# Gating steps, weight-load order and the place of a matrix in a fused attention and mixture-of-experts kernel

**Profiler page.** How to read it: one execution, slowest core, us unless ns; L and a number is a source line. 1 busy time by engine, 2 the same in 40 slices (tenths; PEclk the granted TensorE clock), 3 DMA queues, 4 the chain that set the end, 5 groups by cost and what they waited for, 6 DMA issues and landing times.

```text
span 1069.2 us, 16841 instructions; the slowest of 8 cores (1055.8 to 1069.2 us)
## 1 busy us (share of the span) xinstructions
PE 995.1 (93%) x6283; PEld 409.9 (38%) x6283; DVE 348.2 (33%) x554; ACT 381.5 (36%) x472; POOL 220.0 (21%) x244
## 2 busy tenths in 40 slices
PE   5677679959999999999999999999999999999996
PEld 2332233424333443344333443344334433344442
DVE  5943611306121341125221611153212511162221
ACT  3757825100435215530545035512453055401110
POOL 4420410311311131212211231122021132111111
PEclk7999879979999999999999999999999999999999
DMA  9699798999799879967999979977999899698821
GB/s 260 193 248 233 119 183 151 136 200 175 166 238 153 167 178 185 163 128 184 189 224 186 149 169 189 176 112 184 211 195 181 172 154 190 129 192 171 206 75 61
DMA packets 79127, 186.38 MB, mean 174 GB/s; under 512 B 7583, under 2 KB 7839, under 8 KB 79007
## 3 DMA queue, kind: packets, MB, share of 16 engines
q0 software_dynamic: 65024, 146.72, 76.6%
q1 hardware_dynamic: 14016, 38.50, 11.2%
HBM read 250.44 MB, written 38.86 MB: 271 GB/s over the span
## 4 chain that ended last, share of the span: by engine, by line
PE 81%; DMA 11%; SPq 3%; DVE 1%; POOL 1%; issue 1%; ACT 0%; POOLq 0%; DVEq 0%; ACTq 0%
PE psum L805 41%; PE psum L838 21%; DMA y<-s_ring 6%; PE psum L688 5%; PE psum L702 5%; DMA s_ring<-wexp 3%; PE psum L815 2%; PE psum L795 2%; SPq L344 2%; PE psum L713 2%; PE psum L853 1%; SPq L345 1%; DMA s_moe<-xn_rows,s_lst 1%; DVE s_yg L1224 1%; PE psum L715 1%
## 5 line engine op out<-in xcount | busy, mean ns | idle before, releaser
L805 PE MATMUL psum<-s_xT,s_ring 128*128 128x512 bf16 x2048 | 462.7, 380 | 0.8 <-DVE s_xT L1307 0.8
L1487 ACT ACTIVATE s_Eb<-psum 128x1024 bf16<-128x1024 f32 x256 | 248.3, 1025 | 162.5 <-PE psum L690 162.5
L805 PEld LDWEIGHTS psum<-s_xT,s_ring 128*128 128x128 bf16 x2048 | 192.2, 98 | 261.3 <-issue 45.0
L838 PE MATMUL psum<-s_ring,s_moe 128*128 128x512 bf16 x1024 | 231.8, 384 | 11.5 <-DMA s_ring<-wexp 11.5
L1353 DVE TENSOR_TENSOR s_moe<-s_rl,psum 128x512 bf16<-128x512 bf16 x128 | 88.0, 688 | 438.1 <-PE psum L805 438.1
L1527 ACT ACTIVATE s_rl<-psum 128x512 bf16<-128x512 f32 x128 | 76.5, 597 | 345.3 <-PE psum L805 345.2
L838 PEld LDWEIGHTS psum<-s_ring,s_moe 128*128 128x128 bf16 x1024 | 98.3, 99 | 134.3 <-issue 23.6
L688 PE MATMUL psum<-s_qt,s_P 64*128 64x512 bf16 x256 | 80.9, 388 | 2.4 <-ACT s_cs L1505 1.6
L690 PE MATMUL psum<-s_qt,s_kk 64*128 64x512 bf16 x256 | 81.1, 389 | 0.0
L411 POOL DMA_DIRECT2D s_ring<-wg x32 | 25.4, 800 | 254.0 <-PE psum L815 227.9
L455 POOL DMA_INDIRECT y<-s_yg,s_lsts x32 | 31.7, 990 | 206.6 <-DVE s_yg L1224 206.6
(11 more groups left out here) (187 smaller groups left out, 609.2 us busy)
## 6 DMA issues: line engine op xcount, KB each, us to landing
s_ring<-wg POOLq DMA_DIRECT2D x32, 1024.0 KB, 19.4
s_ring<-wp POOLq DMA_DIRECT2D x32, 1024.0 KB, 28.7
s_ring<-wexp POOLq DMA_DIRECT2D x32, 1024.0 KB, 26.3
s_ring<-x SPq DMA_DIRECT2D x16, 512.0 KB, 13.1
y<-s_ring SPq DMA_DIRECT2D x16, 512.0 KB, 18.1
s_yg<-y SPq DMA_DIRECT2D x16, 512.0 KB, 14.7
y<-s_yg SPq DMA_DIRECT2D x16, 512.0 KB, 9.3
xn_rows<-s_moe SPq DMA_DIRECT2D x16, 256.0 KB, 19.0
```

The source lines that it names most:

```text
L805: mm = t.matmul(bank(2 * k + i), wt[:, c % 4, (ft % 8) * 128:(ft % 8 + 1) * 128], S["xT"][:, c, 0:TC], start=(c == 0), stop=(c == 7))
L838: mm = t.matmul(pb[:, (2 * k + dh) * 512:(2 * k + dh + 1) * 512], hT[:, f, j * 128:(j + 1) * 128], wt[:, f % 4, dh * 512:(dh + 1) * 512], ...
L1487: s.activation(out=S["Eb"][:, n2 % 4, :], in_=slot(WHERE[("S", n2)]), func=AF.Exp, scale=SC).then_inc(m["s_ex"], 1)
```

**Timings so far.**

| | before |
|---|---|
| time, median of 3 | 1073.08 us (1072.05 to 1120.3) |
| the profiled execution's own time | 1070.74 us |
| span of its slowest core (core 4) | 1069.2 us (1055.8 to 1069.2 over the cores) |
| TensorE busy | 995.1 us, 93% of the span |
| VectorE, ScalarE, GpSimd busy | 33%, 36%, 21% |
| mean granted TensorE clock, core 4 | 0.969 |

**Task.**

```python
xn = layernorm(x)
c_q, c_kv = xn @ W_DQ + b_DQ, xn @ W_DKV + b_DKV          # rank 32
q = concat(c_q @ W_UQ + b_UQ, c_q @ W_QR + b_QR)          # 8 heads
k = concat(c_kv @ W_UK + b_UK, xn @ W_KR + b_KR); v = c_kv @ W_UV + b_UV
attn = softmax(q @ k.T / sqrt(160)) @ v @ W_O + b_O
la = (xn @ router_w.T + router_b) / max(temperature, 0.1)
for _ in range(3):
    la -= logsumexp(la, over experts)
    la -= logsumexp(la, over tokens)
gates, idx = top_2(normalised exp(la))                    # per token
moe = sum over the 2 experts e of gates[e] * ((relu(xn @ wg[e]) * (xn @ wp[e])) @ wo[e])
y = x + attn + xn + moe
```

**Change tried.** Four things. The gating steps take 5 exponentials per iteration instead of 7 and begin ahead of the first one, so that the lists come at exponential 29 instead of 37; 6 key tiles of unit 1 instead of 8 run ahead of the experts, the other two in tiles of expert 0. The y stores are counted on two semaphores, the first 12 and the last 4, and GpSimd waits for the last 4 only after it has issued the first gathers. Expert 0's weights are loaded in the order 0, 1, 2, 3, 10, 8, (gathers), 4, 5, 6, 7, W_O, 9, 11; before it was 0, 1, 2, 3, 4, 5, (gathers), W_O, 6, 7, 10, 11, (expert 1's 0 to 3), 8, 9. W_O goes into the buffer of the y rows instead of ring slots 8 and 9, one of its operands moves to another buffer, and its products come after tiles 5, 6 and 7 of expert 0.

```diff
@@ -38,7 +38,7 @@
 BF = ml_dtypes.bfloat16
 
 XSLOTS = 12
-SEM_NAMES = (["qc", "qk", "qwo", "qc2", "xw", "xs", "yi", "wt", "sc", "as"]
+SEM_NAMES = (["qc", "qk", "qwo", "qc2", "xw", "xs", "yi", "yj", "wt", "sc", "as"]
              + ["x%d" % i for i in range(XSLOTS)]
              + ["al%d" % i for i in range(4)] + ["yg%d" % i for i in range(5)]
              + ["w%d" % i for i in range(NW)]
@@ -53,19 +53,22 @@
                 "r_vu", "r_tn", "r_vn", "r_ty", "r_g", "r_pr", "r_vc", "r_vy", "r_y"])
 
 
-GPOS = {"A1": 0, "A2": 1, "P1": 2, "P2": 3, "A3": 4, "P3": 5, "A4": 6}
-GLEN = 7
-A5POS = 3 * GLEN
+
+GPOS = {"A1": -1, "A2": 0, "P1": 1, "P2": 2, "A3": 2, "P3": 3, "A4": 3}
+GLEN = 5
+A5POS = 2 * GLEN + GPOS["A4"]
 RKPOS = A5POS + 10
 LSPOS = RKPOS + 6
 
 
 def gate_steps(n):
     out = []
-    if n < 3 * GLEN:
+    for it in range(3):
         for nm, o in GPOS.items():
-            if n % GLEN == o:
-                out.append((nm, n // GLEN))
+            if it == 0 and nm == "A2":
+                o = GPOS["A1"]
+            if n == it * GLEN + o:
+                out.append((nm, it))
     if n == A5POS:
         out.append(("A5", 0))
     if n == RKPOS:
@@ -88,14 +91,14 @@
 
 
 UNIT_OF = {_e: _e + 1 for _e in range(7)}
-K1 = 8
+K1 = 6
 
 JORD = (0, 4, 1, 2, 3)
 XAT = ((0, 1), (), (2, 3), (4,), ())
 
 GFT = ((1, 2, 3, 4, 5), (10, 11, 12, 13, 14))
 
-WFT = (7, 8, 9)
+WFT = (5, 6, 7)
 
 YFT = (5, 6)
 
@@ -139,7 +142,7 @@
             for nm, it in gate_steps(n2):
                 if nm[0] == "P" or nm in ("RK", "LS"):
                     use((nm, it), (0, 1, 2))
-        if n == 8:
+        if n == LSPOS // 2:
             use(("Q", 1), (0, 1, 2))
     for j in range(5):
         use(("X", 0, j), (0, 1, 2))
@@ -276,7 +279,7 @@
         yg = [S["yg"][:, j, :] for j in range(4)]
         yg.append(S["moe"][:, 16 * CAP + 5 * RW:16 * CAP + 5 * RW + 2 * D].bitcast(F32))
         rs = S["moe"][0:64, 16 * CAP:16 * CAP + 2 * D].bitcast(F32)
-        WO = ring[:, 8:10, :].rearrange("p a (c d) -> p (a c) d", d=D)
+        WO = S["yg"].rearrange("p a b -> p (a b)").bitcast(BF16).rearrange("p (c d) -> p c d", d=D)
         xin = ring[:, 4:10, :].rearrange("p a b -> p (a b)").bitcast(F32).rearrange("p (s d) -> p s d", s=XSLOTS)
         xbk = [S["xT"][:, :, 0:512], S["Eb"].rearrange("p a b -> p (a b)")[:, 0:4096].rearrange(
             "p (c t) -> p c t", c=8)]
@@ -284,7 +287,7 @@
         wuqe, wuke, wuve, rw8 = pre[0:33, 0:1024], pre[0:33, 1024:2048], pre[0:33, 2048:3072], pre[0:8, 3072:4096]
         wuqT = pre[:, 4096:4096 + 8 * 34].rearrange("p (h c) -> p h c", h=8)
         wukT = pre[:, 4400:4400 + 272].rearrange("p (h c) -> p h c", h=8)
-        wuvT = pre[:, 4672:4672 + 272].rearrange("p (h c) -> p h c", h=8)
+        wuvT = S["un"][:, 1, 1536:1536 + 272].rearrange("p (h c) -> p h c", h=8)
         lav = S["la"].rearrange("p (i e) -> p i e", e=8)
         gexv = S["gex"].rearrange("p (i e) -> p i e", e=8)
         laT = S["la"].rearrange("p (i e) -> p e i", e=8)
@@ -341,7 +344,8 @@
             for i in range(NT):
 
                 q.wait_ge(m["p_r"], i + 1)
-                q.dma_start(out=dy[i * 128:(i + 1) * 128, :], in_=xin[:, i % XSLOTS, :]).then_inc(m["yi"], 16)
+                q.dma_start(out=dy[i * 128:(i + 1) * 128, :], in_=xin[:, i % XSLOTS, :]
+                            ).then_inc(m["yi" if i < XSLOTS else "yj"], 16)
                 q.dma_start(out=dxn[i * 128:(i + 1) * 128, 0:D // 2], in_=xn[:, i, :].bitcast(I32)).then_inc(m["xw"], 16)
                 if i + XSLOTS < NT:
                     q.wait_ge(m["yi"], 16 * (i + 1))
@@ -359,7 +363,8 @@
                     i = 4 * b + k
                     q.wait_ge(m["v_y"], i + 1)
                     q.dma_start(out=dy[i * 128:(i + 1) * 128, :], in_=yg[k]).then_inc(m["as"], 16)
-            q.wait_ge(m["yi"], 16 * NT)
+            q.wait_ge(m["yi"], 16 * XSLOTS)
+            q.wait_ge(m["yj"], 16 * (NT - XSLOTS))
             q.wait_ge(m["as"], 16 * NT)
             q.wait_ge(m["sc"], 80 * E)
 
@@ -464,18 +469,19 @@
 
                     g.wait_ge(m["qc"], 16)
                     g.tensor_copy(iobj, iob.unsqueeze(2).broadcast_to([128, 128, 32])).then_inc(m["p_mv"], 1)
+                if i == 5:
+                    g.wait_ge(m["x11"], 16)
+                    load_w(0, 0)
                 if i == 12:
                     g.wait_ge(m["x3"], 32)
-                    load_w(0, 0)
                     load_w(0, 1)
-            g.wait_ge(m["w0"], 16)
-            load_w(0, 2)
+                    load_w(0, 2)
             g.wait_ge(m["w1"], 16)
             load_w(0, 3)
             g.wait_ge(m["w2"], 16)
-            g.wait_ge(m["yi"], 16 * NT)
-            load_w(0, 4)
-            load_w(0, 5)
+            load_w(0, 10)
+            g.wait_ge(m["yi"], 16 * XSLOTS)
+            load_w(0, 8)
 
 
             g.wait_ge(m["t_pj"], NB)
@@ -495,10 +501,11 @@
             g.wait_ge(m["v_ls"], 1)
             for j in range(5):
                 gather_x(0, j)
+            g.wait_ge(m["yj"], 16 * (NT - XSLOTS))
+            for i in range(4, 8):
+                load_w(0, i)
             g.dma_start(out=WO, in_=dw["wo_attn"].rearrange("(c p) d -> p c d", p=128)).then_inc(m["qwo"], 16)
-            load_w(0, 6)
-            load_w(0, 7)
-            load_w(0, 10)
+            load_w(0, 9)
             load_w(0, 11)
             for e in range(E):
                 xft, yft = (GFT[1], GFT[0]) if e in (2, 4, 6) else GFT
@@ -508,8 +515,6 @@
                             load_w(e + 1, i)
                     if e == 0 and ft == 9:
                         g.wait_ge(m["t_wp"], 3)
-                        load_w(0, 8)
-                        load_w(0, 9)
                         g.wait_ge(m["v_ls"], 3)
                     if ft in xft and e + 1 < E:
                         g.wait_ge(m["t_g"], 16 * e + ft)
@@ -1289,15 +1294,15 @@
                         v.tensor_tensor(S["c0"][:, dh * 512:(dh + 1) * 512], bank(2 * k + dh)[0:1, :],
                                         S["c0"][:, dh * 512:(dh + 1) * 512], ALU.add).then_inc(m["v_pre"], 1)
 
-            evac_q(0, WHERE[("Q", 0)])
             v.wait_ge(m["v_tm"], 2 * NB)
             d1(0)
+            evac_q(0, WHERE[("Q", 0)])
+            gating(-1)
             for n2 in range(32 + 2 * K1):
-                if n2 == 17:
-                    evac_q(1, WHERE[("Q", 1)])
                 gating(n2)
                 if n2 == LSPOS:
                     scatter_lists(WHERE[("LS", 0)])
+                    evac_q(1, WHERE[("Q", 1)])
                     finish_unit(0)
 
             def evac_rows(e, j):
```

**Outcome.** The kernel needs nearly the same time, 0.48% more.

The changed kernel takes 1076.32 us (median of 7, 1075.33 to 1078.28) against 1072.08 us for the kernel before beside it (7 runs): ratio 1.0048, 95% interval 1.0035 to 1.0060. Some executions of these kernels ran at a lower TensorE clock on some of the cores and took up to some 170 us longer; the ratios leave them out. A gain of 16 us was forecast; it came out 4 to 5 us slower. The profiled execution took 1078.28 us; its slowest core is core 6 with a span of 1076.7 us, 7.5 us more than core 4 before, so the two profiled executions lie somewhat further apart than the medians.

What follows compares the result with a forecast made beforehand. Two places in the first 240 us were taken to bind, expert 0's start and its down projection: -9 - 17 + 7 + 2 + 1 = -16 us, about 1057 us, 8 times in 10 between 1042 and 1071.

Steps and rivals of the forecast that it cites:

- The start of expert 0: Start of expert 0: 9 us sooner, counting only idle DMA time (about 5 us) and 4 us for the first load.
- The wait for the output matrix: Expert 0: the matrix, queued behind loads 4 to 7, lands after its product is due; TensorE waits about 7 us.
- The down projection: Expert 0's down projection: the wait for ring slots 8 and 9 goes, 15 us, plus about 2 at the lower clock.
- The first load at row tile 5: Ahead of expert 0: the first weight load, issued earlier, wins 4 us of the start's 9.
- The sooner lists: Start of expert 0: lists come eight exponentials sooner and need only the first twelve stores; part of the 9 us start.
- The two key tiles: Two key tiles move into expert 0 at 1.1 us each: 2 us given back.
- The gathers of y rows: Gathers of y rows behind expert 1's loads, together with denser transfers early, cost perhaps 1 us.
- The strongest way to the other side: Early loads slow stores, gathers no sooner, matrix 25 us late, y rows hold the down projection: about 1080 us.

**Why the forecast was wrong.**

The kernel became 0.48% slower because what the down projection of expert 0 gave, 16 us, was more than taken back ahead of it by two waits for transfers. The main cause is the late start of expert 0: its first gathers, and all that GpSimd issues behind them, waited for a 64 KB write of the gate weights that took 24.8 us. With loads 10 and 8 moved behind the gathers and the matrix, and nothing else different, the write took 3.1 us and the kernel 1062.47 us, 0.9926 of the kernel before and so 1.2% under the changed kernel. The second cause is the wait for the output matrix. Where it stands it is the larger of the two, some 16 us against 6.7 us of a later start, but part of it goes when the write is repaired, and its own repair gives back less: with the matrix alone loaded ahead of loads 4 to 7 the kernel took 1066.07 us, ratio 0.9962, 0.9% under the changed kernel.

Between the slowest cores of the two profiles: expert 0's first up projection at 153.2 instead of 146.5 us, +6.7; its up projections 91.5 instead of 74.6 us, +16.9; from their end to the issue of expert 1's wo quarters 38.2 instead of 54.2 us, -16.0. The sum, +7.6 us, is what that issue moved (282.93 against 275.31 us) and what the span shows.

- **The start of expert 0, forecast -9 us: wrong in sign.** The step that failed was to count only bytes and idle transfer time ahead of the gathers (5 us of idle time, and 4 us for the early first load). The gathers did not wait for bytes: they wait for the 64 KB write of the gate weights, which SyncE issues behind its stores and which the forecast left out. With loads 10 and 8 running beside it and the stores, and the early first load having delayed the row tiles, the write took 24.8 us, and from 130 to 140 us, while the gathers waited for it until 138 us, the transfer engines were busy for a share of 0.23. With loads 10 and 8 behind the gathers the first gather went out as soon as the lists were there (119.6 us on the slowest core against 139.1), expert 0's first up projection came at 141.7 instead of 153.2 us, and the wait for the matrix fell from 13.3 to 6.7 us. As GpSimd issues loads 4 to 7 and the matrix after the gathers, a delay there delays the matrix too. The start differs by core and execution: 141.0 to 149.5 us over the eight cores before (median 143.9), 138.6 to 153.2 us in the changed kernel (median 148.6). In the kernel before the same write had held the first gather on two of the eight cores, so the wait could be read from its profile, though not from core 4, whose rows the forecast used. How much of the write's time is due to the loads beside it and how much to the stores ahead of it stays open. In the kernel before, with every y store landed, it took 18.5 and 13.4 us where two loads were issued just ahead of it and at most 4.6 us where it went out first. With loads 10 and 8 behind the gathers, the first load late and the matrix ahead of loads 4 to 7, it was issued sooner and took 10.3 to 14.5 us without loads 10 and 8 beside it.
- **The wait for the output matrix, forecast +7 us: the mechanism was right, the size was not.** The forecast had the matrix land 40 us after the gathers and TensorE want it 33 us after them. It landed 45 us after them (193.9 and 148.4 us) and was wanted after 32. The up projections took 91.5 us with the wait and 75.5 us in the kernel with the matrix ahead of loads 4 to 7, so it cost about 16 us: 13.3 us idle, then matmuls at a granted clock of 0.54 in the stretch from 190 to 200 us, close to the lower of TensorE's two levels (1.2 GHz, 0.50). The clock after an idle of that length was left out of this term, though it had been counted in the down projection's. All eight cores had this wait, 8.1 to 14.3 us. With the matrix ahead of loads 4 to 7 it landed 17.9 us after its issue instead of 45.6, and no new wait for weights appeared. So it was the order, not the bytes. The Trainium skill ("DMA: Bandwidth & Descriptors", section "Two DMAs through the same engine are not ordered") says that within one queue of one transfer engine descriptors start in order, though they do not have to finish so; that agrees with 45.6 us behind four loads and 17.9 us ahead of them.
- **The down projection, forecast -17 us: right.** The wait for the quarters in ring slots 8 and 9 (11.5 us idle, and matmuls at the lower clock: 0.50 granted from 230 to 240 us) is gone on every core; the stretch is 16.0 us shorter.
- **The first load at row tile 5, counted as 4 us won: it lost 4.** It ran beside the stores that free the buffers of the last four row tiles. On the eight cores the store of the third row tile took 10.4 to 13.8 us, against 5.4 to 6.2 us on the five cores of the kernel before whose chain shows it, and GpSimd handled the last row tile at 65.4 to 71.4 us instead of 60.6 to 62.6 us. With this load alone put back to row tile 12 the kernel took 1071.43 us, ratio 1.0013 against 1.0048. The Trainium skill ("DMA: Bandwidth & Descriptors", section "Queues, rings and completion order") says that an engine takes turns between the queues that have work, packet by packet; the store that doubled beside one load agrees with that.
- **The sooner lists: right that they come sooner, wrong that it counts.** With the gating steps alone put back the ratio was 1.0042 against 1.0048: nothing, as the lists lay for 17 us. What they are worth once the write is out of the way was not tested.
- **The two key tiles, forecast +2 us.** Without the wait for the matrix the up projections took 75.5 us, 0.9 us more than before. The gathers of y rows, forecast +1 us, held nothing in the changed kernel. With the first load late, loads 10 and 8 behind the gathers and the matrix ahead of loads 4 to 7, all three together, they are the next wait, 13.7 us on the slowest core, and the kernel stays at 1062.36 us.

The strongest way to the other side that was named has the early loads slow the stores, the gathers land no sooner and the matrix come 25 us late. But for the y rows, and with a wait of 13.3 us for the matrix, that is what happened: the kernel took 1076.3 us where that way was given 1080. It was known, and the stated range, 1042 to 1071 us, left it out.

**What to carry to other kernels.**

Where transfers wait in a queue, price each consumer by what stands ahead of its transfer in that queue and by when it is wanted, not by the bytes in all: put a transfer that is wanted at tile 5 ahead of those wanted at tile 8. Before moving a load earlier, look for small writes and stores that others wait for, on every core and not only on the slowest, and ask what runs beside them. When a wait is removed, follow the next transfer of the same queue: three repairs together gave no more than the best one here (1062.36 against 1062.47 us), since the wait moved to the gathers behind.

**What the runs showed of the hardware.**

A write of 64 KB in short pieces (32 bytes to each of 2048 rows) took from 3.0 us (a core of the kernel with loads 10 and 8 behind the gathers) to 29.1 us (a core of the kernel with the first load alone put back) from issue to landing, by what stood ahead of it and ran beside it. In the changed kernel, around the end of its 24.8 us (130 to 140 us), the transfer engines moved only 49 GB/s at a share of 0.23; what held the write there is not shown. The cores of one chip differ more than expected in such a phase: the first gather of the changed kernel went out between 125.4 and 139.1 us and the spans ran from 1059.5 to 1076.7 us, while from the end of expert 0 on the distance between the cores stayed as it was.
